# Sinkhorn: two of four groups share one PSUM bank, one clamp, one turn and one reciprocal

**Profiler page.** The page is one execution under the profiler, slowest core; times in us unless marked ns, Lnnn a source line. Parts: engine busy times, 40 slices in busy tenths (PEclk is TensorE's granted clock), DMA queues, the critical chain, the costliest instruction groups (busy, mean ns, idle before and its releaser), DMA issues. The chain is left out here.

```text
span 535.8 us, 24067 instructions
## 1 busy us (share of the span) xinstructions
PE 478.4 (89%) x9034; PEld 394.5 (74%) x9034; DVE 358.0 (67%) x1277; ACT 326.7 (61%) x820; POOL 236.4 (44%) x588
## 2 busy tenths in 40 slices
PE   0799999999999998999999987899989887799992
PEld 0589999999967445666665766788778676699992
DVE  5778887888787666677666545579888873434440
ACT  4455555555546934666656665678776754587770
POOL 3244444444452001233545446454777755455552
PEclk9999999999999999999999999899999987799998
DMA  8261000000000273322250004300111143154110
GB/s 246 76 212 66 0 0 0 0 0 0 0 1 2 72 163 90 66 59 59 55 163 1 2 1 176 142 1 1 52 52 45 63 137 115 57 156 133 61 35 8
DMA packets 24192, 34.39 MB, mean 64 GB/s; under 512 B 3616, under 2 KB 17957, under 8 KB 23752
## 3 DMA queue, kind: packets, MB, share of 16 engines
q1 hardware_dynamic: 21360, 27.23, 18.2%
q0 software_dynamic: 2784, 6.56, 3.4%
HBM read 25.98 MB, written 8.26 MB: 64 GB/s over the span
## 5 line engine op out<-in xcount | busy, mean ns | idle before, releaser
L217 ACT ACTIVATE den_v<-ps_g,floor 128x128 f32<-128x128 f32 x124 | 45.4, 367 | 44.9 <-PE ps_g L241 40.9
L255 PE MATMUL ps_g<-buf_b,v_pad 128*32 128x128 f32 x1984 | 66.9, 275 | 2.2 <-DVE v_pad L340 1.9
L241 PE MATMUL ps_g<-buf_a,u_pad 128*32 128x128 f32 x1984 | 67.4, 277 | 0.3
L241 PEld LDWEIGHTS ps_g<-buf_a,u_pad 128*32 128x32 f32 x1984 | 53.6, 112 | 1.9 <-DVE u_pad L355 1.1
L1380 POOL DMA_INDIRECT out<-buf_d,token_i x39 | 38.6, 991 | 34.8 <-DVE buf_c L1901 23.5
L255 PEld LDWEIGHTS ps_g<-buf_b,v_pad 128*32 128x32 f32 x1984 | 50.6, 110 | 3.2 <-DVE v_pad L340 2.5
L726 PE MATMUL ps_h<-buf_c,up 128*128 128x512 f32 x96 | 49.1, 607 | 0.6 <-DVE buf_c L999 0.4
L340 DVE RECIPROCAL v_pad<-ps_g 128x32 f32<-128x32 f32 x124 | 38.9, 334 | 14.0 <-PE ps_g L247 11.6
L1594 PE MATMUL ps_ss<-xT,buf_d 128*128 128x128 f32 x312 | 44.9, 291 | 0.3 <-issue 0.2
L199 POOL TENSOR_SCALAR held_u<-inv_u 128x8 f32<-128x8 f32 x124 | 24.4, 197 | 45.2 <-DVE inv_u L349 44.4
L1387 POOL TENSOR_TENSOR vb<-vn,row_mask 128x1024 f32<-128x1024 f32 x16 | 30.2, 1890 | 29.9 <-PE ps_o L1497 21.9
(11 more groups left out here) (368 smaller groups left out, 1241.3 us busy)
## 6 DMA issues: line engine op xcount, KB each, us to landing
cw_b<-cw_d SPq DMA_DIRECT2D x16, 512.0 KB, 7.7
buf_c<-sorted_x SPq DMA_DIRECT2D x39, 136.0 KB
buf_a<-in_x SPq DMA_DIRECT2D x4, 512.0 KB, 5.8
buf_b<-in_x_t SPq DMA_DIRECT2D x4, 512.0 KB, 7.2
buf_d<-in_x_nt SPq DMA_DIRECT2D x1, 2048.0 KB, 9.1
x<-in_w SPq DMA_DIRECT2D x1, 2048.0 KB, 7.7
buf_b<-in_w SPq DMA_DIRECT2D x1, 2048.0 KB, 12.9
sorted_x<-nobody SPq DMA_DIRECT2D x1, 1088.0 KB, 11.1
```

The lines of the kernel that those rows point to most:

```text
L217: fn(den_v[:, h, :], ps_v[h], ACT.Relu, bias=floor[:]).then_inc(v_den, 1)
L241: last = mm(ps_v[h][32 * j:32 * j + 32, :], u_pad[:, h, j, 32 * i:32 * i + 32], K[:, t * D:(t + 1) * D], start=i == 0, stop=i == TI - 1)
L255: last = mm(ps_u[h][32 * c:32 * c + 32, :], v_pad[:, h, c, 32 * i:32 * i + 32], KT[:, b * N:(b + BG) * N], start=i == 0, stop=i == TI - 1)
```

**Starting point.**

| what | before |
|---|---|
| time, median of 3 | 537.76 us (536.28 to 537.89) |
| profiled execution, its time | 537.56 us |
| profiled execution, its span | 535.8 us |
| TensorE matmul, busy | 478.4 us (89%) |
| VectorE, busy | 358.0 us (67%) |
| ScalarE, busy | 326.7 us (61%) |
| column products, L241, busy | 67.4 us in 1984 matmuls |
| row products, L255, busy | 66.9 us in 1984 matmuls |
| clamps, L217, busy | 45.4 us in 124 |
| turns, L247, busy | 31.2 us in 992 matmuls |
| reciprocals of v, L340, busy | 38.9 us in 124 |

**Computes.**

```python
K = exp(-M / MU); K = K / max(K.sum((-2, -1)), EPS)
u, u_prev, v = r, 1, 0
for _ in range(ITERS + 1):                       # 31 rounds
    active = max(sqrt(sum((u - u_prev) ** 2))) > TOL
    v_new = c / max(einsum('bnm,bnk->bmk', K, u), EPS)
    u_new = r / max(einsum('bnm,bmk->bnk', K, v_new), EPS)
    u, u_prev, v = (u_new, u, v_new) if active else (u, u_prev, v)
P = u * K * v.T
```

**Modification.** The column products of groups 0 and 1 are summed into the bank of group 0. The u of group 1 stands 8 columns further in its padded block of 32, so that its sums land in rows of the bank that group 0 leaves at zero. One clamp follows group 1, one turn with a selection matrix of 64 columns writes the denominators of both groups, and one reciprocal writes both padded v. Groups 2 and 3 stay as they are. The selection matrix is built with one more GpSimd instruction.

```diff
-        pick = mem.sb("pick", [P, BG, BG, TI])
+        pick = mem.sb("pick", [P, 2, BG, BG, TI])
+        ps_pair = ps_g[0][:, 2 * D:2 * D + 2 * BW].rearrange("p (c i q) -> p c i q", c=2 * BG, q=BG)
         def diagonal_u(h):
-            return u_pad[:, h].rearrange("p j (i w) -> p (j i) w", w=WIDE)[:, :, 0:BG]
+            first = BW // BG if h == 1 else 0
+            return u_pad[:, h].rearrange("p j (i w) -> p (j i) w", w=WIDE)[:, :, first:first + BG]
...
                 with nc.scalar.Fori(0, NG * ITERS, NG) as i:
-                    for h in range(NG):
+                    act.wait_ge(v_mm, i + 2)
+                    fn(den_v[:, 0, :], ps_v[0], ACT.Relu, bias=floor[:]).then_inc(v_den, 2)
+                    for h in range(2, NG):
                         act.wait_ge(v_mm, i + h + 1)
...
-                            last = mm(ps_v[h][32 * j:32 * j + 32, :], u_pad[:, h, j, 32 * i:32 * i + 32], K[:, t * D:(t + 1) * D],
-                                      start=i == 0, stop=i == TI - 1)
-                    last.then_inc(v_mm, 1)
+                            last = mm(ps_v[h if h > 1 else 0][32 * j:32 * j + 32, :], u_pad[:, h, j, 32 * i:32 * i + 32],
+                                      K[:, t * D:(t + 1) * D], start=i == 0 and h != 1, stop=i == TI - 1 and h != 0)
+                    if h != 0:
+                        last.then_inc(v_mm, 2 if h == 1 else 1)
                 def turn(h):
+                    both = h == 0
+                    wide = 2 * BW if both else BW
                     for q in range(4):
-                        last = mm(ps_g[h][32 * q:32 * q + 32, 2 * D:2 * D + BW], den_v[:, h, 32 * q:32 * q + 32],
-                                  pick[:].rearrange("p c j i -> p (c j i)"), start=True, stop=True)
-                    last.then_inc(t_mm, 1)
+                        last = mm(ps_g[h][32 * q:32 * q + 32, 2 * D:2 * D + wide], den_v[:, h, 32 * q:32 * q + 32],
+                                  pick[:].rearrange("p k c j i -> p (k c j i)")[:, 0:wide], start=True, stop=True)
+                    last.then_inc(t_mm, 2 if both else 1)
...
-                    pe.wait_ge(v_den, i + 1)
+                    pe.wait_ge(v_den, i + 2)
                     turn(0)
-                    pe.wait_ge(v_den, i + 2)
-                    turn(1)
...
-                    pe.wait_ge(v_ready, i + 1)
+                    pe.wait_ge(v_ready, i + 2)
...
+                def invert_pair(i):
+                    dve.wait_ge(t_mm, i + 2)
+                    dve.wait_ge(s["v_kept"], i + NG)
+                    v.reciprocal(v_pad[:, 0:2].rearrange("p g c (i w) -> p (g c) i w", w=WIDE)[:, :, :, 0:BG], ps_pair).then_inc(v_ready, 2)
...
                 def one_round(i):
-                    invert(0, i)
-                    invert(1, i)
+                    invert_pair(i)
                     invert(2, i)
```

More of the change, by code:

```diff
@@ L168, in _ @@
                 c.step(g.memset(pick[:], 0.0))
[L169 to L172, removed]
+                for k in range(2):
+                    c.step(g.affine_select(out=pick[:, k], in_=pick[:, k], compare_op=ALU.not_equal, fill=1.0, base=-(BW // BG) * k,
+                                           pattern=[[-1, BG], [-32, BG], [-BG, TI]], channel_multiplier=1))
+                flat = pick[:].rearrange("p k c j i -> p (k c) j i")
+                c.step(g.affine_select(out=flat, in_=flat, compare_op=ALU.not_equal, fill=1.0, base=1 - P,
+                                       pattern=[[0, 2 * BG], [0, BG], [0, TI]], channel_multiplier=1))
                 c.step(g.memset(floor[:], -EPS))
@@ L211, in _ @@
                     fn(of_group(KT[:], h), of_group(KT[:], h), ACT.Exp, scale=-1.0 / MU).then_inc(s["kt_exp"], 1)
-                act.wait_ge(s["made"], 17)
+                act.wait_ge(s["made"], 18)
                 act.sem_inc(s["v_kept"], NG)
                 with nc.scalar.Fori(0, NG * ITERS, NG) as i:
-                    for h in range(NG):
+                    act.wait_ge(v_mm, i + 2)
+                    fn(den_v[:, 0, :], ps_v[0], ACT.Relu, bias=floor[:]).then_inc(v_den, 2)
+                    for h in range(2, NG):
                         act.wait_ge(v_mm, i + h + 1)
@@ L230, in _ @@
                 mm = nc.tensor.matmul
-                pe.wait_ge(s["made"], 17)
+                pe.wait_ge(s["made"], 18)
                 pe.wait_ge(s["ksums"], NG)
@@ L312, in _ @@
                     v.tensor_reduce(ksum[:, n * TG:(n + 1) * TG], Kv[:, n * TG:(n + 1) * TG, :], AX.X, ALU.add).then_inc(s["ksums"], 1)
-                dve.wait_ge(s["made"], 17)
+                dve.wait_ge(s["made"], 18)
                 dve.wait_ge(s["cr_in"], 32)
@@ L356, in spread @@
                                            in1=r_blk[:, h * TG:(h + 1) * TG, :], op0=ALU.min, op1=ALU.mult).then_inc(u_ready[h], NG)
-                for h in range(NG):
+                scale_by_c(0)
+                invert_pair(0)
+                scale_by_c(1)
+                for h in range(2, NG):
                     scale_by_c(h)
```

**Forecast.** A round was taken as a loop of waits, TensorE nearly always busy. Row products start some 0.44 us later, about 0.08 returns: 0.36 us times 31 rounds, about 11 us, giving 549 us, range 542 to 554.

**Effect.** Change in run time: +2.7%.

The changed kernel takes 551.3 us (550.92 to 551.91 in 8 runs) where the kernel before takes 536.72 us (535.48 to 538.31 in 8 runs): a ratio of 1.027, 95% interval 1.0253 to 1.0286, 14.6 us slower. The profiled execution has a span of 548.0 us, before 535.8.

What follows compares the result with a forecast made beforehand.

Steps and rivals of the forecast that it cites:

- The clamp and turn that go free nothing: Sinkhorn rounds: the removed clamp overlapped the matmuls of group 1, so removing it frees nothing on the path.
- The turn starts 0.2 us later: The one turn waits for the clamp following group 1, ending about 85.08 us, 0.2 us after group 0's turn began.
- From the turn's start to the reciprocal's it stays 0.47 us, plus perhaps 0.05: Gap from turn to reciprocal each round: unchanged at 0.47 us, plus perhaps 0.05 for a turn of 64 columns.
- The reciprocal of 64 takes 525 ns, 0.19 us more than the one waited for: First row products wait for a 64-element reciprocal: about 525 ns at 6 ns an element, 0.19 us more than before.
- Some 0.08 us come back: Later in the round, group 3's turn will find its clamp ready, returning about 0.08 us of the delay.
- The shared bank by itself: Rival in the experiments: the shared sum is the cost, whatever follows; sum and clamp alone 14 to 15 us slower.
- the later clamp by itself: Rival in the experiments: the later clamp is the whole cost; the later turn alone 14 to 15 us slower.
- The way that would have ended at 535 us: Rival: wider reciprocal costs nothing extra, delay vanishes in idle time, turn saves some 0.1 us a round; chance of faster 0.06.

**Why the prediction was right, and which of its terms were too small.**

The prediction was 549 us in a range of 542 to 554; the kernel took 551.3 us, against 536.72 before. Mechanism and direction held; the sum of the delays was too small, 0.36 us a round where the trace shows 0.476, which in 31 rounds is 14.8 us.

The main cause is the joint reciprocal. In the kernel before, the first row products waited for a reciprocal of 32 elements, of group 0 alone; after the change they wait for one of 64 that serves two groups, takes 0.20 us longer and starts later, since its denominators come from a clamp behind group 1. From the start of the column products to the first row products it is 2.82 us instead of 2.29: 0.25 of this lies before the turn, 0.09 between the turn and the reciprocal, 0.19 behind the reciprocal's start, and 0.07 comes back later in the round. With one sum, one clamp and one turn kept, but two reciprocals of 32 from a bank of their own, of which the first releases the row products, the kernel took 546.46 us, and its round was 4.34 us instead of 4.61: 0.27 of the 0.476 us. With the joint reciprocal alone put into the kernel before it took 549.77 us, by its ratio 11.2 us slower of the 14.6.

- The clamp and turn that go free nothing: right. ScalarE is busy for 11.4 us less and VectorE for 8.4 us less (2.4 of them in the reciprocals of v), while the kernel is slower. The first row products wait for one result and not for a freer engine: in the kernel before too they start 0.06 us after the end of group 0's reciprocal (85.70 and 85.76 us).
- The turn starts 0.2 us later, because it waits for a clamp behind group 1: nearly right. It starts 0.25 us later (1.67 us after the column products' start instead of 1.42). Of this, 0.19 belong to the later clamp as such: with nothing but the turn of group 0 held back to the clamp of group 1 the kernel took 539.71 us, 2.1 us slower than the 537.65 of the kernel before beside it. The other 0.06 came with the sharing: the clamp of the shared sum starts 1.25 us after the column products do, while the second clamp of the kernel with the late turn starts after 1.19. With shared sum and single clamp alone, two turns and two reciprocals, the kernel took 542.32 us.
- From the turn's start to the reciprocal's it stays 0.47 us, plus perhaps 0.05: too small. The mean before is 0.45, after the change 0.54. The turn of 64 columns accounts for some 0.05 (0.48 with two reciprocals behind it, 0.43 with two turns of 32); with the joint reciprocal it is 0.06 more.
- The reciprocal of 64 takes 525 ns, 0.19 us more than the one waited for: the difference was right, the length was too small. It takes 558 ns, and the row products start 0.61 us after it instead of 0.42. The 525 started from the mean of 334 ns for 32 elements, which reciprocals that overlap the one ahead pull down; one that starts alone takes 356 to 359. From 32 to 64 elements it is 0.20 us, 6.2 ns an element, near the 6 that the prediction used; that is in part luck, since with 358 in place of 334 its step from 8 to 32 gives 7.0. The Trainium skill, page "VectorE: DVE Perf Modes", section "First, the fixed hardware budget", says that the reciprocal is an iterated divide with a repeat count of 8; the trace agrees in kind, since an element costs 6.2 ns here and 1.0 ns in a `tensor_tensor` (192 ns for 32 elements, 292 for 128).
- Some 0.08 us come back: right. Between the first row products and the next column products it is 1.79 us instead of 1.86, and the wait before the turn of group 3, 4.5 us in 24 rounds before, is gone.

Two other accounts of a slower kernel fell as well. The shared bank by itself is not the cost: 542.32 us with everything up to the clamp as after the change. Nor is the later clamp by itself: 539.71 us.

The way that would have ended at 535 us, a wider reciprocal at no cost, the late start lost in idle time and the saved turn gained on TensorE, failed throughout: the reciprocal cost 0.20 us more, the wait of 0.19 us a round in the kernel before was too small to hold a delay of 0.53, and TensorE's matmuls, without any idle time in 40 to 140 us before, stand idle there for 9.83 us after.

A reciprocal split in two in its place would still read the second half from the bank of group 0 while the first row products write into that bank. The Trainium skill, page "PSUM — Partial Sum Buffer", section "PSUM bank collisions raise a hardware error", says that two engines may not be in the same bank and quarter of the partitions at once; no run here shows a collision. That is why the kernel with two reciprocals has them read a bank of their own.

What stays open is why the clamp of the shared sum starts 0.06 us later than the second of two clamps, with the column products issued at the same pace; that is about an eighth of the loss, and no run varied it. The 0.06 us by which the joint reciprocal starts later behind the same turn seems to belong to the wider instruction and not to the bank that it reads: with only the reciprocals joined, it starts 0.49 us after a turn of 32 columns, and with only the later turn, a reciprocal of 32 from the same bank starts 0.42 us after a turn as wide.

**What to carry to other kernels.**

Joining two short instructions may save engine time (11.4 us of ScalarE here, but hardly any in the reciprocals: 0.56 us for the joint one, 0.57 for the two) and costs the first consumer: it now waits for the later of the two inputs and for the longer operation, and where the loop is a ring of waits, in which each step waits for the result of another engine, that decides. Before joining work of staggered groups, ask who waits for the first half, and put the price of one joint operation against that of the first one alone, not against the sum of both. By the same reckoning, which no run here tried, joining is for groups whose consumer needs both halves anyway, or that lie behind another wait.

**What the runs showed of the hardware.**

A fp32 reciprocal on VectorE is dear by the element: 192 ns for 8 elements a partition, 252 for 16, 356 to 359 for 32 from PSUM when it starts alone, 558 for 64. The one of 32 elements from SBUF in the kernel before takes 353 ns, much as from PSUM. One that follows another begins before that has ended: two of 32 in a row take 0.57 us, as long as one of 64. The transpose of 128 elements from PSUM takes 295 to 306 ns, less than one reciprocal of 32 that starts alone.

A delay on this ring of waits does not always come through whole: 0.19 us at the turn lengthened the steady round by 0.10 us, while a wait in front of a later turn, 0.19 us a round, disappeared; with that wait gone, the 0.27 us that the joint reciprocal adds to the kernel with two came through in full.
